# Two PSUM banks for weighted sums and two for maxima, re-dealt: one for the sums, three for the maxima

### What does this kernel compute?

```python
# layer 0
qkv = einsum('oc,bcn->bon', w_qkv, x.reshape(B, C, N)).reshape(B, 3, nh, hd, N)
attn = softmax(einsum('bhdn,bhdm->bhnm', q, k) * hd ** -0.5)
out = einsum('oc,bcn->bon', w_proj, einsum('bhnm,bhdm->bhdn', attn, v).reshape(B, C, N))
x = group_norm(out, 8 groups) * gamma + beta + x
# layer 1
h = group_norm(x, 8 groups) * norm_w + norm_b
q, k, v = split(conv1x1(h, qkv_w, qkv_b), 3)
h = einsum('bhij,bhcj->bhci', softmax(einsum('bhci,bhcj->bhij', q, k) * hd ** -0.5), v)
x = x + conv1x1(h, proj_w, proj_b)
```

### What was edited?

The weighted sums of all units but a layer's last use o_bank0. The maxima outside the opening (head 0 of pair 0) take three banks in turn, the third being o_bank1, and wait for the read of the maximum that last held their bank; those of the opening stay with two. A sum now waits until the one before it has been divided, where it waited for the one before that. The last sum of a layer is made in o_bank1 and waits until the layer's last maximum has been read.

```diff
--- before.py
+++ after.py
@@ -138,6 +138,18 @@
     MAX_INDEX = {m: n for n, m in enumerate(maxima)}
     SHIFTS = {m: n for n, m in enumerate(m for m in maxima if m[0] == "shift")}
 
+
+    MAX_BANK, MAX_WAIT, held_by = [], [], {}
+    for n, m in enumerate(maxima):
+        if m == ("max", m[1], 0, 0, 0, 0):
+            turn_of = 0
+        opening = m[2:4] == (0, 0)
+        b = turn_of % (2 if opening else 3)
+        turn_of += 1
+        MAX_BANK.append(b)
+        MAX_WAIT.append(held_by.get(b))
+        held_by[b] = n
+
     def side_slots(p):
 
         looks = p < PAIRS - 1
@@ -280,8 +292,8 @@
         minus_half = sb("minus_half", [P, CT], F32)
 
         s_bank = [bank("s_bank0"), bank("s_bank1")]
-        m_bank = [bank("m_bank0"), bank("m_bank1")]
         o_bank = [bank("o_bank0"), bank("o_bank1")]
+        m_bank = [bank("m_bank0"), bank("m_bank1"), o_bank[1]]
         g_bank = [bank("g_bank0"), bank("g_bank1")]
         open_bank = {Q0: o_bank[0], Q1: o_bank[1], K0: g_bank[0], K1: g_bank[1], "v": s_bank[1]}
 
@@ -329,6 +341,10 @@
         def shift_row(h):
             return HALF if h == 0 else 0
 
+        def sums_bank(u):
+
+            return o_bank[u == UNITS - 1]
+
         def half_cols(nh):
             return slice(nh * COLS, (nh + 1) * COLS)
 
@@ -343,7 +359,7 @@
 
             first = INDEX[("turn", L, PAIRS - 1, 1)] % 2
             if nh:
-                return (m_bank + s_bank)[ot]
+                return (m_bank[0:2] + s_bank)[ot]
             return g_bank[first] if ot % 2 == 0 else g_bank[1 - first]
 
         def stage(L, p):
@@ -594,9 +610,9 @@
 
                 what, L, p, h, *rest = item
                 n = MAX_INDEX[item]
-                if n >= 2:
-                    pe.wait_ge(max_read, n - 1)
-                m = m_bank[n % 2]
+                if MAX_WAIT[n] is not None:
+                    pe.wait_ge(max_read, MAX_WAIT[n] + 1)
+                m = m_bank[MAX_BANK[n]]
                 if what == "shift":
                     pe.wait_ge(rows_joined, SHIFTS[item] + 1)
                     pe.transpose(m[:, 0:P], full_rows, ident).then_inc(max_made, 1)
@@ -663,11 +679,11 @@
             def weighted_sum(L, u, q):
 
                 p, h, buf = u // 4, (u // 2) % 2, u % 2
-                st, o, U = p % 2, o_bank[buf], L * UNITS + u
+                st, o, U = p % 2, sums_bank(u), L * UNITS + u
                 if q == 0:
                     pe.wait_ge(p_rest, L * POOL_RESTS + (MT // 2) * (u + 1))
-                    if U >= 2:
-                        pe.wait_ge(o_read, U - 1)
+                    if u:
+                        pe.wait_ge(o_read, U)
                     if u == 0:
                         pe.wait_ge(open_rest, L * RESTS + OPEN_REST["v"] + 1)
                     if u % 4 == 0:
@@ -685,9 +701,9 @@
             def last_sum(L, mt):
 
                 p, u = PAIRS - 1, UNITS - 1
-                st, o, buf, h = p % 2, o_bank[u % 2], u % 2, 1
+                st, o, buf, h = p % 2, sums_bank(u), u % 2, 1
                 if mt == 0:
-                    pe.wait_ge(o_read, (L + 1) * UNITS - 2)
+                    pe.wait_ge(max_read, MAX_INDEX[("shift", L, p, 1, 0)] + 1)
                 if mt >= MT - 2:
                     pe.wait_ge(p_rest_last, 2 * L + mt - (MT - 2) + 1)
                 elif mt % 2 == 0:
@@ -1050,7 +1066,7 @@
                 if u % 4 == 0 and U:
 
                     dve.wait_ge(g_made, INDEX[("turn", L, p - 1, 1) if p else ("turn", L - 1, PAIRS - 1, 1)] + 1)
-                o = o_bank[u % 2][:, 0:QT * (HALF + 1)].rearrange("p (q d) -> p q d", d=HALF + 1)
+                o = sums_bank(u)[:, 0:QT * (HALF + 1)].rearrange("p (q d) -> p q d", d=HALF + 1)
                 dve.reciprocal(recip[:, u % 2, :], o[:, :, HALF]).then_inc(o_recip, 1)
                 dve.wait_ge(o_recip, U + 1)
                 dve.tensor_tensor(o_pair[:, nh * QT:(nh + 1) * QT, own(h)], o[:, :, 0:HALF],
```

### What does the profiler show before the change?

One profiled execution on the slowest core, in us unless ns is written; L12 is line 12 of the kernel. 1 busy time (PEld: TensorE's weight loads), 2 busy tenths in 40 slices (PEclk: granted clock), 3 DMA queues, 4 the chain that ended last, 5 costly groups with the idle time before them and its releaser, 6 DMA issues.

```text
span 525.1 us, 14289 instructions; the slowest of 8 cores (522.8 to 525.1 us)
## 1 busy us (share of the span) xinstructions
PE 464.1 (88%) x5272; PEld 274.5 (52%) x5272; DVE 333.3 (63%) x558; ACT 379.8 (72%) x707; POOL 304.4 (58%) x168
## 2 busy tenths in 40 slices
PE   3998989999898999899618989989989989999996
PEld 1343565557554666456303535755567545665652
DVE  3777695787768857714477676865763777573043
ACT  4656779888787987985514476877898869979730
POOL 7544577558654886682032564666467647868820
PEclk9999999999999999999958999999999999999999
DMA  7700140000000400100000100200000002000004
GB/s 235 227 23 2 39 123 3 21 21 3 2 7 16 123 2 2 62 2 2 1 1 11 31 1 22 63 1 1 22 23 1 1 22 62 3 2 2 2 22 140
DMA packets 10115, 17.74 MB, mean 34 GB/s; under 512 B 1344, under 2 KB 5440, under 8 KB 10048
## 3 DMA queue, kind: packets, MB, share of 16 engines
q1 hardware_dynamic: 10048, 16.83, 11.5%
HBM read 10.50 MB, written 2.10 MB: 24 GB/s over the span
## 4 chain that ended last, share of the span: by engine, by line
PE 64%; ACT 13%; DVE 10%; issue 9%; POOL 2%; DMA 1%; POOLq 0%; ACTq 0%; DVEq 0%; SPq 0%
PE g_bank L589 15%; PE m_bank L607 9%; PE s_bank L659 8%; PE s_bank L660 7%; PE o_bank L678 4%; PE o_bank L679 4%; PE o_bank L680 4%; DVE maxes L1035 4%; ACT p_f L911 4%; ACT p_hi L912 4%; PE g_bank L614 4%; PE o_bank L713 2%; PE s_bank L614 1%; DVE w_lo L993 1%; PE g_bank L713 1%
## 5 line engine op out<-in xcount | busy, mean ns | idle before, releaser
L502 POOL TENSOR_TENSOR p_lo<-p_f,p_hi 128x1024 f16<-128x1024 f32 x126 | 269.7, 2144 | 144.5 <-ACT p_hi L912 144.1
L1035 DVE TENSOR_REDUCE maxes<-m_bank 128x1 f32<-128x512 f32 x256 | 170.4, 687 | 57.3 <-PE m_bank L607 55.1
L911 ACT ACTIVATE p_f<-s_bank 128x512 f32<-128x512 f32 x256 | 154.5, 603 | 58.7 <-PE s_bank L660 53.2
L912 ACT ACTIVATE p_hi<-s_bank 128x512 f16<-128x512 f32 x256 | 154.7, 604 | 0.0
L659 PE MATMUL s_bank<-q_a,k_a 128*128 128x512 f16 x256 | 97.1, 379 | 9.8 <-ACT p_hi L912 6.4
L607 PE MATMUL m_bank<-k_a,q_a 128*128 128x512 f16 (+1 forms) x256 | 90.6, 379 | 16.9 <-DVE maxes L1035 12.2
L678 PE MATMUL o_bank<-v,p_hi 128*128 128x65 f16 x960 | 99.3, 195 | 0.7 <-issue 0.2
L679 PE MATMUL o_bank<-v,p_hi 128*128 128x64 f16 x960 | 99.4, 193 | 0.0
L680 PE MATMUL o_bank<-v,p_lo 128*128 128x65 f16 x960 | 99.1, 193 | 0.0
L660 PE MATMUL s_bank<-q_b,k_b 128*128 128x512 f16 x256 | 97.0, 379 | 0.0
L678 PEld LDWEIGHTS o_bank<-v,p_hi 128*128 128x128 f16 x960 | 88.5, 97 | 9.7 <-issue 2.9
(11 more groups left out here) (168 smaller groups left out, 687.5 us busy)
## 6 DMA issues: line engine op xcount, KB each, us to landing
w_in<-w_qkv SPq DMA_DIRECT2D x5, 768.0 KB, 7.3
x_f<-x SPq DMA_DIRECT2D x4, 512.0 KB, 7.3
proj_in<-w_proj SPq DMA_DIRECT2D x4, 512.0 KB, 6.4
k_b<-k_a SPq DMA_DIRECT2D x16, 128.0 KB, 2.3
q_a<-q_a SPq DMA_DIRECT2D x16, 128.0 KB, 2.3
out<-y SPq DMA_DIRECT2D x8, 256.0 KB, 2.9
y<-w_qkv SPq DMA_DIRECT2D x2, 768.0 KB, 12.9
w_in<-w_qkv SPq DMA_DIRECT2D x4, 192.0 KB, 6.2
```

Of the source, the lines that this page charges most:

```text
L502: pool.tensor_tensor(p_lo[:, u % 2, mt:mt + 2, :], p_f32[:, j % RING, :].rearrange("p (t n) -> p t n", t=2), p_hi[:, u % 2, mt:mt + 2, :], ...
L911: act.activation(p_f32[:, j % RING, half_cols(T % 2)], s[:, :], ACT.Exp, scale=EXP_SCALE)
L912: act.activation(p_hi[:, u % 2, T % MT, :], s[:, :], ACT.Exp, scale=EXP_SCALE).then_inc(p_made, 1)
L1035: dve.tensor_reduce(maxes[:, h, mh, nt:nt + 1], m[:, :], AX.X, ALU.max).then_inc(max_read, 1)
```

### How fast was the old version?

| | |
|---|---|
| time, median of 3 runs | 526.81 us (526.45 to 527.0) |
| time of the profiled execution | 526.68 us |
| its span on the slowest core | 525.1 us (cores 522.8 to 525.1) |
| granted TensorE clock, both dies | 0.98 |
| PE busy | 464.1 us (88%) |
| ACT busy | 379.8 us (72%) |
| DVE busy | 333.3 us (63%) |
| POOL busy | 304.4 us (58%) |

### What was predicted before the run?

The prediction took TensorE, busy 88% of the span, to set the pace in both layers' attention. Half of 13.3 us of maxima waits, 6.5 us, off 526.8 gave 520.3 us, between 516.5 and 525.8.

### Did it help?

The kernel now needs 1.6% less time.

The changed kernel takes 518.17 us (median, 517.17 to 519.53) against 526.87 us for the kernel before on the same chip: a ratio of 0.9839, 95% interval 0.9826 to 0.9852, about 8.5 us less. Its profiled execution took 517.22 us, with a span of 515.7 us on the slowest core.

What follows compares the result with a forecast made beforehand.

Steps and rivals of the forecast that it cites:

- Direction and place: Attention of both layers: a third bank shortens TensorE's waits of maxima outside the openings, 13.3 us; 0.77 chance of faster.
- The amount there was to win: Maxima waits at L607: 12.2 us behind tile reductions plus 2.1 us behind shift reads, 13.3 us outside the openings.
- Half of it given back: Of 13.3 us half is kept, 6.5 us; long waits only shrink, and some returns as waits on ACT or POOL.
- The long pieces as the reason: Maxima waits come where DVE has a long piece between two maxima: a 2.28 us w_lo ahead of a 1.86 us wait.
- The price of the shared bank: Each weighted sum waits for the previous divide; 1.3 us margin at a tight place, a few closing for some tenths each.
- the forecast's other side: Most of 32 sums wait 0.3 to 0.5 us, 10 to 16 against 8 to 10 us won: about 529; slower 0.11.

### Why was the prediction right, and where it was off?

- **Direction and place: right.** The prediction said that TensorE loses 13.3 us outside the openings of the layers to maxima that find both banks unread, that a third bank takes about half, and 520.3 us. The time is 518.2 us. The main cause is the third bank: with the sums sharing a bank but the maxima left at two, the kernel took 527.3 us against 527.4 us; with the third bank as well, 518.2 us. The gaps ahead of maxima in TensorE's stream, taken from the starts of its matmuls, fell from 21.2 us in 46 to 4.6 us in 17.
- **The amount there was to win: too small.** The prediction summed the waits as the profile lists them, 14.3 us. By the distances between the starts of the matmuls it was 21.2 us in the two attentions. A matmul of 512 columns is recorded for 0.379 us and passes on after 0.216 us, so every stall has 0.16 us that the profile counts as busy, and the shortest stalls aren't listed at all. PE's busy time in the two attentions fell by 3.8 us with the same matmuls, which is that part coming out.
- **Half of it given back: about right as a share, by luck.** The prediction took half of the 13.3 us as kept, for long waits that only shrink and for time that comes back. The third bank took 16.6 of 21.2 us, more than that, and 6.6 us came back, 0.4 of it; 10.0 of 21.2 us is again about half, of a larger sum. The prediction named ACT and POOL for the return. In the changed kernel ACT took 1.3 us of it (gaps ahead of scores 16.8 to 18.1 us), and VectorE most: the joined rows 3.0 us and the weighted sums 2.1 us, a part of that POOL's (0.5 us more shown). POOL's larger part is indirect. Where VectorE, now earlier, begins a low part of the weights (it reads two SBUF operands) while GpSimd makes a low part of the exponentials (p_lo) and not ahead of it, the piece lasts 1.57 us in place of 0.55 us; 2.7 us of such growth, in three pieces, stand right ahead of the three joined rows whose gaps grew. No run was made to separate this, but two bear it out: with all such pieces left out no gap ahead of joined rows is left (their plain length is off VectorE then too), and when another order of VectorE's work put one piece ahead of p_lo (0.55 us in place of 2.27 us), a gap of 1.94 us behind it went.
- **The long pieces as the reason: only part of it.** The prediction read the case from one 1.86 us wait behind a 2.28 us w_lo, VectorE's low part of the weights. The four longest gaps, each behind such a piece, gave 6.6 of the 16.6 us (7.7 us went, and 1.1 us came at the next maximum). With all such pieces left out of the attention in both kernels, the third bank was still worth 6.3 us (1.5 us to either side) in place of 8.5. Most of the gain is in many short stalls: TensorE sends maxima in twos and threes 0.22 us apart, VectorE takes 0.69 us for each, and with two banks TensorE's order stands at the next one. With the third bank for the dense maxima of pair 0 alone (head 1, two or three to a slot) the kernel gained 3.3 us, with it for all the others 5.9 us.
- **The price of the shared bank: right.** The prediction gave the sums at least 1.3 us between the divide and the next sum. Alone, the sharing cost nothing (ratio 0.9996, 0.9986 to 1.0006). Once TensorE runs ahead, two sums wait 0.56 us each for their divide; the forecast's other side, 32 sums waiting 0.3 to 0.5 us each and 529 us in all, didn't come. With the divide put ahead of the maxima of its slot the two waits went, 0.73 us each by the starts, and 0.59 us of each came back three slots later; the kernel took 517.7 us, which is not told apart from 518.2 us.
- **Left open:** how much of the 6.6 us would go with a better order of VectorE's work, above all one that keeps its pieces with two SBUF operands from beginning under p_lo. One order was tried; it was not made for that, and shortened the two attentions by 0.65 us.

### What carries over to other kernels?

An engine that reads a ring of banks slower than a burst fills it stalls the writer once per burst, and one more bank is worth that stall at every burst, not only at the places with long waits; count the stalls as well as their length. A bank can be had where a buffer's twin is idle: look for a reader that is done two stages before the next write, and check the price of the sharing alone. Ahead of a change that removes stalls of TensorE, measure from start to start, and expect the time to come back partly wherever TensorE next needs the same slow engine. When an engine gets ahead, look at what its operations now run beside: here the same operation took 0.55 or 1.57 us by whether it began before or after another engine's.

### What did the runs show of the hardware that was not expected?

**A stall of TensorE is longer than the wait listed for it.** The 1.86 us wait of the kernel before stood between matmuls that started at 158.56 and 160.81 us, 2.25 us apart, where 0.22 us is the pace: 2.03 us lost. The Trainium skill (Perfetto Trace Analysis, Identifying the Most-Contended Engine) says that TensorE's busy share is a poor measure because pipelined instructions look smaller in the trace. Here it is a poor measure for another reason, since in this record they overlap: the share rose only from 88% to 89% as 10.0 us of gaps went. The first of the two matmuls in the kernel before:

```profile
158.56 0.38 PE L607 MATMUL m_bank<-k_a,q_a 128*128 128x512 f16 x1
```

**A w_lo of VectorE that begins under GpSimd's p_lo ends half a microsecond after it, however early it began.** By its size it is 0.41 us (384 columns) or 0.55 us (512). The 24 w_lo that read w_in have a median of 0.552 us and a longest of 2.343 us in the kernel before. In the changed kernel POOL's p_lo runs from 155.22 for 2.13 us, to 157.35; the w_lo that starts at 155.61 ends at 157.89. In the kernel before the pair is the same:

```profile
157.27 2.12 POOL L502 TENSOR_TENSOR p_lo<-p_f,p_hi 128x1024 f16<-128x1024 f32 x1 [1.90 <-ACT p_hi L912]
```

It ends at 159.39 us, and the w_lo that starts at 157.66 us ends at 159.94 us. The reductions, which read PSUM, stay at 0.67 to 0.69 us under the same operation of POOL. The Trainium skill (SBUF — State Buffer, SBUF: two separate sides) says that a VectorE operation with two SBUF inputs and a GpSimd operation that reads SBUF exclude each other for the whole instruction; the trace agrees, since w_lo has two SBUF inputs and its 0.5 us comes after POOL's end. With the divide put ahead of its slot's maxima one pair moved apart. First the changed kernel, then that run:

```profile
130.55 2.13 POOL L518 TENSOR_TENSOR p_lo<-p_f,p_hi 128x1024 f16<-128x1024 f32 x1 [0.72 <-ACT p_hi L928]
130.84 2.27 DVE L1009 SCALAR_TENSOR_TENSOR w_lo<-w_in,w_hi 128x384 f16<-128x384 f32 x1
```

```profile
130.15 0.55 DVE L1009 SCALAR_TENSOR_TENSOR w_lo<-w_in,w_hi 128x384 f16<-128x384 f32 x1
130.48 2.21 POOL L518 TENSOR_TENSOR p_lo<-p_f,p_hi 128x1024 f16<-128x1024 f32 x1 [0.72 <-ACT p_hi L928]
```

Begun first, the w_lo takes 0.55 us. The other way round it is POOL that waits: in the kernel before, the p_lo that starts at 152.70 us, 0.01 us behind a w_lo of 0.69 us, takes 2.67 us where 2.13 us is its median.
